# A new order of steps within a head pass, on four engines

**Profiler page.** One profiled execution on the slowest core, in us unless ns is written; L12 is line 12 of the kernel. 1 busy time (PEld: TensorE's weight loads), 2 busy tenths in 40 slices (PEclk: granted clock), 3 DMA queues, 4 the chain that ended last, 5 costly groups with the idle time before them and its releaser, 6 DMA issues. The chain is left out here.

```text
span 729.5 us, 10970 instructions
## 1 busy us (share of the span) xinstructions
PE 660.2 (90%) x3297; PEld 448.2 (61%) x3298; DVE 556.2 (76%) x864; ACT 452.6 (62%) x1252; POOL 433.6 (59%) x379
## 2 busy tenths in 40 slices
PE   3579989999999999999999999978999889969994
PEld 2355867777778677677677777754554443348541
DVE  5756989899899898898898989955360359998446
ACT  2248859769788797796986976966233555412100
POOL 3759778888988988987998898852220000012002
PEclk9989999999999999999999999999999999979997
DMA  8344651441351242243144123130010000020003
GB/s 291 95 133 123 195 151 44 116 131 41 96 140 44 76 147 54 69 135 86 44 122 110 45 73 87 38 138 0 1 57 1 1 1 1 0 91 2 0 1 115
DMA packets 29469, 56.46 MB, mean 77 GB/s; under 512 B 4705, under 2 KB 4961, under 8 KB 28898
## 3 DMA queue, kind: packets, MB, share of 16 engines
q1 hardware_dynamic: 29410, 55.76, 26.9%
HBM read 32.67 MB, written 2.10 MB: 48 GB/s over the span
## 5 line engine op out<-in xcount | busy, mean ns | idle before, releaser
L943 DVE SCALAR_TENSOR_TENSOR arena<-ps,arena 128x512 f32<-128x512 f32 x288 | 213.5, 746 | 42.3 <-PE ps L1250 28.7
L1250 PE MATMUL ps<-x_hi,w_sb 128*128 128x512 f32 x384 | 176.1, 459 | 27.8 <-DVE x_lo L925 19.4
L971 DVE SCALAR_TENSOR_TENSOR y<-ps,arena,y 128x512 f32<-128x512 f32 x192 | 138.3, 742 | 28.8 <-PE ps L1309 28.7
L1250 PE MATMUL ps<-x_lo,w_sb 128*128 128x512 f32 x384 | 152.6, 397 | 0.0
L668 ACT ACTIVATE arena<-ps,arena 128x512 f32<-128x512 f32 x96 | 67.6, 704 | 98.7 <-PE ps L1250 88.2
L1309 PE MATMUL ps<-heads_hi,wo_sb 128*128 128x512 f32 x256 | 115.4, 451 | 7.3 <-DVE arena L943 3.0
L558 POOL TENSOR_TENSOR y<-arena,y 128x512 f32<-128x512 f32 x64 | 82.2, 1285 | 63.6 <-ACT arena L718 60.4
L540 POOL TENSOR_TENSOR arena<-arena,consts 128x512 f32<-128x512 f32 x80 | 103.5, 1294 | 27.2 <-DMA arena<-arena 25.6
L1250 PEld LDWEIGHTS ps<-x_hi,w_sb 128*128 128x128 f32 x384 | 73.3, 191 | 70.5 <-issue 34.0
L534 POOL TENSOR_TENSOR arena<-arena,consts 128x512 f32<-128x512 f32 x80 | 104.0, 1300 | 7.8 <-DVE arena L943 7.2
L550 POOL TENSOR_TENSOR arena<-arena 128x512 f32<-128x512 f32 x80 | 103.4, 1293 | 5.8
(11 more groups left out here) (117 smaller groups left out, 948.1 us busy)
## 6 DMA issues: line engine op xcount, KB each, us to landing
arena<-arena SPq DMA_DIRECT2D x160, 128.0 KB, 2.3
arena<-in_qkv SPq DMA_DIRECT2D x48, 256.0 KB, 3.7
arena<-in_o SPq DMA_DIRECT2D x32, 256.0 KB, 3.8
arena<-in_x_t SPq DMA_DIRECT2D x8, 256.0 KB, 5.6
y<-in_x SPq DMA_DIRECT2D x4, 512.0 KB, 4.2
arena<-in_ctx_t SPq DMA_DIRECT2D x4, 512.0 KB, 5.8
out<-y SPq DMA_DIRECT2D x8, 256.0 KB, 2.2
arena<-in_wk SPq DMA_DIRECT2D x1, 1024.0 KB, 5.9
```

The source lines that it names most:

```text
L943: nc.vector.scalar_tensor_tensor(acc, product_bank(f"G{KC * c + g}"), scale_of(p // 2, c, g), acc, ALU.mult, ALU.add).then_inc(dve_scaled, 1)
L971: nc.vector.scalar_tensor_tensor(dst, by_tile(out_bank(p, u)), out_scale_of(p // 2, u), dst, ALU.mult, ALU.add).then_inc(out_added, 1)
L1250: mm = nc.tensor.matmul(product_bank(f"G{u}"), w_sb[:, c, g, :], part[:, g, half * HALF:(half + 1) * HALF], start=(k == 0), stop=(k == 1))
```

**Timings so far.**

| quantity | value |
|---|---|
| time of the kernel, median of 3 | 731.64 us |
| profiled execution, its own time | 731.3 us |
| its span in the trace | 729.5 us |
| TensorE matmul busy | 660.2 us (90%) |
| VectorE busy | 556.2 us (76%) |
| ScalarE busy | 452.6 us (62%) |
| GpSimd busy | 433.6 us (59%) |
| mean granted TensorE clock | 0.978 |

**Reference program.**

```python
w = (qw.astype(jnp.float32) - ZERO) * jnp.repeat(scales, GS, axis=0)
...
q = _dequant_matmul(hidden_states, qw_q, scales_q).reshape(b, s, NH, HD).transpose(0, 2, 1, 3)
k = _dequant_matmul(hidden_states, qw_k, scales_k).reshape(b, s, NKV, HD).transpose(0, 2, 1, 3)
v = _dequant_matmul(hidden_states, qw_v, scales_v).reshape(b, s, NKV, HD).transpose(0, 2, 1, 3)
q = _apply_rope(q, cos, sin)
k = _apply_rope(k, cos, sin)
...
scores = jnp.einsum('bhqd,bhkd->bhqk', q, k) / math.sqrt(HD)
scores = jnp.where(causal[None, None], scores, jnp.finfo(scores.dtype).min)
attn = jax.nn.softmax(scores.astype(jnp.float32), axis=-1).astype(q.dtype)
ctx = jnp.einsum('bhqk,bhkd->bhqd', attn, v)
return _dequant_matmul(ctx, qw_o, scales_o)
```

**Change tried.** The calls in the four `phase` functions (GpSimd, ScalarE, VectorE, TensorE) and the list PRODUCTS stand in another order. Each engine has the same steps and the same waits as before; the PSUM bank of a product follows from its place in the list, so the banks and what a product waits for follow the new order. For VectorE and TensorE only the new order is shown; the old one is in the code above.

```diff
@@ -52,8 +52,8 @@
 PRODUCTS = (
-    "G0 G1 G2 G3 G4 G5 O0 G6 G7 G8 O1 G9 G10 G11 O2 O3 G12 O4 O5 O6 G13 O7 G14 G15 G16 O8 O9 G17 O10 G18 G19 "
-    "G20 O11 O12 G21 G22 G23 O13 O14 O15").split()
+    "G0 G1 G2 O0 G3 G4 G5 G6 O1 G7 G8 G9 G10 G11 O2 O3 O4 O5 G12 O6 O7 O8 G13 G14 G15 O9 G16 G17 G18 G19 G20 "
+    "G21 O10 O11 G22 G23 O12 O13 O14 O15").split()
 TURNS = "V T0 T1 T2 T3".split()
@@ -588,19 +588,19 @@
                 cosine(0)
                 weights(0)
                 sine(0)
+                weights(1)
+                total(0)
+                cosine(2)
+                weights(2)
                 outs(3)
-                total(0)
                 sine(2)
-                cosine(2)
+                outs(7)
+                cosine(3)
                 total(2)
-                cosine(3)
-                outs(7)
-                weights(1)
+                weights(3)
                 sine(3)
                 total(3)
                 cosine(4)
-                weights(2)
-                weights(3)
                 sine(4)
                 cosine(5)
                 total(4)
@@ -608,8 +608,8 @@
                 total(5)
                 outs(11)
                 weights(4)
+                weights(5)
                 outs(15)
-                weights(5)
             for c in range(NT):
                 wait(pool, w_first_in[c], 16)
...
@@ -773,39 +773,39 @@
                 scale_groups(0)
                 scale_groups(1)
+                exp(0)
                 scale_groups(2)
                 seed(2)
                 norm(0)
+                copy_values()
+                exp(1)
                 outs(3)
+                seed(3)
+                copy_turned(0)
+                weights(0)
                 scale_groups(3)
+                outs(7)
+                exp(2)
                 norm(1)
+                weights(1)
                 copy_head(0)
                 scale_groups(4)
+                norm(2)
+                seed(4)
                 copy_turned(1)
+                scale_groups(5)
                 exp(3)
                 copy_head(1)
                 copy_turned(2)
+                norm(3)
                 outs(11)
+                weights(2)
                 copy_head(2)
                 copy_turned(3)
                 seed(5)
                 outs(15)
                 weights(3)
+                copy_head(3)
             phase(-1)
             cut_x(1)
...
@@ -996,37 +996,37 @@
                     if f >= 0:
                         cut_heads(n + s)
+                add_groups(0, 1, 2)
                 outs(0)
+                add_groups(0, 3)
+                add_groups(1, 1)
                 maximum(0)
+                add_groups(1, 2)
+                outs(1)
                 add_groups(1, 3)
+                inv(0)
                 maximum(1)
+                add_groups(2, 1, 2, 3)
+                outs(2)
+                maximum(2)
+                outs(4, 5, 6)
                 inv(1)
+                outs(8)
                 add_groups(3, 1, 2)
                 inv(2)
                 add_groups(3, 3)
+                outs(9)
                 cut(0)
                 add_groups(4, 1)
+                maximum(3)
+                add_groups(4, 2, 3)
                 outs(10)
+                add_groups(5, 1)
                 inv(3)
                 cut(1)
+                add_groups(5, 2, 3)
                 cut(2)
+                outs(12, 13, 14)
                 cut(3)
             phase(-1)
```

More of the change, by code:

```diff
@@ L775, in phase @@
                 scale_groups(1)
+                exp(0)
                 scale_groups(2)
-                exp(0)
-                exp(1)
                 seed(2)
                 norm(0)
+                copy_values()
+                exp(1)
                 outs(3)
+                seed(3)
+                copy_turned(0)
+                weights(0)
                 scale_groups(3)
-                copy_values()
-                seed(3)
+                outs(7)
+                exp(2)
                 norm(1)
[L786 to L789, removed]
+                weights(1)
                 copy_head(0)
                 scale_groups(4)
+                norm(2)
+                seed(4)
                 copy_turned(1)
-                norm(2)
+                scale_groups(5)
                 exp(3)
@@ L796, in phase @@
                 copy_turned(2)
-                scale_groups(5)
+                norm(3)
                 outs(11)
-                norm(3)
+                weights(2)
                 copy_head(2)
-                seed(4)
                 copy_turned(3)
-                weights(1)
-                weights(2)
                 seed(5)
-                copy_head(3)
                 outs(15)
                 weights(3)
+                copy_head(3)
             phase(-1)
@@ L997, in cut @@
                         cut_heads(n + s)
-                add_groups(0, 1, 2, 3)
-                add_groups(1, 1, 2)
+                add_groups(0, 1, 2)
                 outs(0)
+                add_groups(0, 3)
+                add_groups(1, 1)
                 maximum(0)
+                add_groups(1, 2)
+                outs(1)
                 add_groups(1, 3)
+                inv(0)
                 maximum(1)
[L1005 to L1008, removed]
+                add_groups(2, 1, 2, 3)
+                outs(2)
+                maximum(2)
+                outs(4, 5, 6)
                 inv(1)
-                outs(2, 4, 5, 6)
-                maximum(2)
+                outs(8)
                 add_groups(3, 1, 2)
-                maximum(3)
                 inv(2)
                 add_groups(3, 3)
+                outs(9)
                 cut(0)
-                outs(8)
                 add_groups(4, 1)
-                outs(9)
-                add_groups(4, 2)
+                maximum(3)
+                add_groups(4, 2, 3)
                 outs(10)
-                add_groups(4, 3)
+                add_groups(5, 1)
                 inv(3)
                 cut(1)
-                outs(12)
-                add_groups(5, 1, 2)
+                add_groups(5, 2, 3)
                 cut(2)
-                add_groups(5, 3)
-                outs(13, 14)
+                outs(12, 13, 14)
                 cut(3)
@@ L1341, in weigh @@
                         weigh_v(n + s)
-                groups(0, 0, 1, 2, 3)
+                groups(0, 0, 1, 2)
+                outs(0)
+                groups(0, 3)
                 groups(1, 0, 1)
-                outs(0)
-                groups(1, 2, 3)
                 score(0)
+                groups(1, 2)
+                outs(1)
+                groups(1, 3)
                 groups(2, 0)
                 score(1)
-                outs(1)
-                groups(2, 1, 2, 3)
-                outs(2)
+                groups(2, 1, 2)
                 turn_values()
-                outs(3)
-                groups(3, 0)
[L1356 to L1360, removed]
-                score(3)
[L1362 to L1367, removed]
+                groups(2, 3)
+                score(2)
+                outs(2, 3, 4)
+                turn(0)
+                outs(5)
+                groups(3, 0)
+                outs(6, 7, 8)
+                groups(3, 1, 2, 3)
+                outs(9)
+                weigh(0)
+                groups(4, 0, 1)
+                turn(1)
+                score(3)
+                groups(4, 2, 3)
+                groups(5, 0, 1)
                 outs(10)
-                groups(4, 2)
                 weigh(1)
                 turn(2)
[L1372 to L1375, removed]
+                outs(11)
+                groups(5, 2, 3)
+                outs(12)
                 weigh(2)
-                groups(5, 2)
                 turn(3)
-                groups(5, 3)
-                outs(13, 14)
+                outs(13, 14, 15)
                 weigh(3)
-                outs(15)
             pe.wait_ge(x_hi_ready, KC)
```

**Predicted.** VectorE's work, about 26.3 us of a 29.5 us pass, was taken as the floor. A tenth of its 3.2 us of waits a pass, 0.33 us over 15 passes, gave 5 us won: 726.5 us, range 716 to 736.

**After the run.** The edit saved 1.7% of the run time.

The new order takes 719.87 us (median of 4 runs, 719.27 to 720.51) against 731.82 us of the kernel before beside it (4 runs, 731.45 to 734.67): ratio 0.983, interval 0.981 to 0.985, 11.95 us less. The profiled execution spans 717.5 us against 729.5 us.

A forecast was written before the change was run, and what follows sets the result against it.

The forecast's parts named there:

- The sum: VectorE's 51.9 us of waits over 16.3 passes, 3.2 us a pass; a tenth won, 0.33 us a pass, 5 us over 15.
- No engine is saturated and two take turns waiting.: Head passes: VectorE waits 28.7 and 23.2 us for products, TensorE's weight loads 15.5 us for VectorE to free a bank.
- the first maxima: VectorE's first maxima, spread with output products among the projections; expected to take part of the two-sided waiting, not priced separately.
- The first output product from seventh to fourth: O0 put fourth instead of seventh in the burst, expected to help take part of the two-sided waiting; not priced separately.
- the burst: Products said to come in bursts where VectorE is behind, then stay away where it has caught up.
- The 0.5 us a pass: TensorE's expected wait at the early O0 for the heads' split, where it already loses about as much to banks.
- The late scores of the fourth block: Fourth block's scores come late; with early O0 they might stop TensorE with VectorE empty behind it.
- my way to the other side: Late fourth scores and early O0 cost half a microsecond a pass over the win, 15 times: 739 us; slower chance 0.28.
- The floor: About 26.3 us of VectorE work in a 29.5 us pass, which order can't pass, leaving 3.2 us to win.

**Why the prediction was right in direction and wrong in size.**

- **The sum.** I forecast 5 us won, as a tenth of the 51.9 us that VectorE waited for products. 11.95 us were won, 0.78 us a pass instead of 0.33 us. This is the step that failed: the fraction was a guess upon the wrong engine's waits. VectorE's waits for products fell from 51.9 to 20.0 us while its wait for ScalarE's copy of the heads rose from 6.6 to 21.1 us; neither is what the pass gained. (The 51.9 us also fell upon some 15 passes, not the 16.3 that I divided by: the head passes end about 503 us into the trace.)
- **"No engine is saturated and two take turns waiting."** The part on TensorE held: its weight loads had waited 15.5 us for VectorE's adds to free banks, and now wait 4.8 us. That was the row to price. Call the opening the stretch from the first projection product of a pass to its first scores, counted from that product's second matmul, as its first is now held up by the last weigh. The opening took 5.46 us and takes 3.78 us with two products fewer, 4.69 us for the same work at 0.46 us a product: 0.77 us won. The rest of the pass took 23.90 us and takes 24.80 us with two products more: nothing won. So the gain of a pass stands in its opening, where one pass of the old trace lost 1.5 us to short gaps, most of 0.1 to 0.4 us. Summing these gaps on TensorE would have given a bound of 1.5 us a pass and an estimate nearer the result.
- **The cause.** What the win cannot do without is the place of the first attention scores, behind seven products instead of nine. With it alone put back behind nine the new order took 734.1 us, ratio 1.004 against the kernel before: all 12 us gone. The prediction spoke of "the first maxima" spread among the projections and never priced this. Yet the place is not the whole of it. With the scores put back the opening was still 0.54 us shorter than in the old order, and the rest of the pass 0.79 us longer, mainly because the third block's scores then waited 9.4 us in all for ScalarE's mask, behind the late first exponential. So the rest of the new order saves bank waits in the opening, and the early scores keep the softmax chain from giving that back later; which of the other moves saves them stays open.
- **The condition.** In the old order the same move of the scores alone made the kernel slower, 743.1 us, since TensorE then waited 19.2 us in all for the last rotation on GpSimd, which ended 5.4 us into the pass. In the new order it ends at 3.8 us. That the late projections stand earlier in it and so bring the rotation forward is read from the two traces (VectorE's last add of the pass ends 28.4 us after the pass's start before and 26.2 us now); no run isolated it, and none gave the old order an early rotation alone. With the last two projection products moved one place later the rotation came 0.6 us later, the pass was 0.18 us longer and the kernel took 718.7 us, so it has some slack.
- **The first output product from seventh to fourth.** I named it first and expected it to relieve the burst. It is worth nothing by itself: the new order with it put back took 720.3 us, the old order with it moved 732.6 us. The 0.5 us a pass that I expected TensorE to wait there for the heads did come (7.6 us in 15 waits), in place of a bank wait.
- **The late scores of the fourth block** were the core of my way to the other side, a loss that would give 739 us. They cost little: TensorE's weight loads waited 5.6 us in 17 waits for normalised weights, 7.5 us in 24 before, and 6.9 us in 11 waits for the copy of turned weights, 2.5 us in 4 before.
- **The floor** of 26.3 us of VectorE work a pass was not reached; the pass is 28.58 us.

The Trainium skill, Perfetto Trace Analysis, section Identifying the Most-Contended Engine, says that matmul busy time misjudges TensorE, as its instructions are pipelined, and to judge by its arithmetic rate and the share of weight loads instead. The traces agree: from 240 to 360 us weight loads rose from 88.10 to 90.68 us, 2.9%, and the pass shrank by 2.7%; matmul busy rose by 1.5%. The same page's Optimization Strategy says to look for the gaps on the engine that matters and for what blocks each, which is the reading that the sum lacked.

**What to carry to other kernels.**

In a software pipeline that repeats, lay out one period as a table of start times for each step, subtract the undisturbed time of a step, and see in which stretch the busiest engine's gaps lie; total waits of another engine don't price a new order. A step that starts a long chain (here the first scores, ahead of maximum, exponential and mask) belongs as early as its inputs allow; moved ahead of them, it only stops its engine (743.1 us against 730.9 us here). When products take banks in turn, each move also changes whose read a product waits for: the last two projection products moved two places later brought one of them into a bank that ScalarE read late, and the kernel took 732.9 us instead of 719.9 us.

Taking one step of a new order back shows whether the win needs it, not where the win arises: here the step put back cost mostly the middle of the pass, while the win stood in the opening.

**What the runs showed of the hardware.**

VectorE takes 0.66 us from start to start for independent adds out of PSUM and 0.85 us where an add waits for the sum of the one before. Two rows of its timeline in the new order, two adds each, the first pair upon the same sum (G1, G2), the second upon different ones (G3, G5):

```profile
242.81 1.61 DVE L943 SCALAR_TENSOR_TENSOR arena<-ps,arena 128x512 f32<-128x512 f32 x2
...
244.99 1.40 DVE L943 SCALAR_TENSOR_TENSOR arena<-ps,arena 128x512 f32<-128x512 f32 x2
```

At 0.75 us for one add, the pairs span 1.61 and 1.40 us. The Trainium skill, VectorE: DVE Perf Modes, section The DRAIN you can't avoid, reports that a semaphore behind each of eight copies cost nothing. No run here leaves the semaphores out: every add sets one. What costs 0.2 us here is to wait for the instruction just before, and an unrelated step between hides it. The kernel's time didn't hang on it: with the first output product back in its old place, which makes one more such pair a pass, it was 720.3 us, the same within the noise.
